# Moving the next scores to the head of the fourth unit of an attention cycle

**Trace summary.** The page is one execution under the profiler, slowest core; times in us unless marked ns, Lnnn a source line. Parts: engine busy times, 40 slices in busy tenths (PEclk is TensorE's granted clock), DMA queues, the critical chain, the costliest instruction groups (busy, mean ns, idle before and its releaser), DMA issues.

```text
span 310.5 us, 4121 instructions; the slowest of 8 cores (306.2 to 310.5 us)
## 1 busy us (share of the span) xinstructions
PE 254.0 (82%) x1284; PEld 192.3 (62%) x1284; DVE 232.5 (75%) x387; ACT 198.1 (64%) x421; POOL 168.4 (54%) x184
## 2 busy tenths in 40 slices
PE   8599779999889999899899677679947678544595
PEld 8488658777678787698687466468833235332142
DVE  1755566867666869988988996846863999997993
ACT  1565697998986789979979846440485589720000
POOL 2573345227545437776374497732683697825900
PEclk9899999999979999999999979989875998955879
DMA  6972432632542213644625435103930000000003
GB/s 165 307 201 92 126 104 78 169 101 70 143 131 68 68 34 103 183 157 121 186 77 167 130 76 182 50 0 108 298 138 0 0 0 0 1 2 0 0 0 135
DMA packets 15349, 30.82 MB, mean 99 GB/s; under 512 B 1888, under 2 KB 2016, under 8 KB 14816
## 3 DMA queue, kind: packets, MB, share of 16 engines
q1 hardware_dynamic: 15328, 30.56, 33.2%
HBM read 27.41 MB, written 1.05 MB: 92 GB/s over the span
## 4 chain that ended last, share of the span: by engine, by line
PE 51%; DVE 22%; issue 11%; ACT 8%; DMA 4%; POOL 3%; SPq 0%; DVEq 0%; POOLq 0%; ACTq 0%
PE banks L956 9%; PE banks L1034 7%; PE banks L948 7%; PE banks L1015 6%; PE banks L1133 4%; PE banks L1026 3%; DVE conv L880 3%; PE banks L1005 3%; PE banks L1027 3%; PE banks L1006 3%; DVE chunk_max L889 3%; DVE hidden L873 2%; DMA x_sb<-in_x 2%; ACT probs L558 2%; PE banks L975 2%
## 5 line engine op out<-in xcount | busy, mean ns | idle before, releaser
L434 POOL TENSOR_SCALAR probs<-probs,inv_sum 128x512 f32<-128x512 f32 x64 | 43.6, 694 | 69.4 <-DVE inv_sum L749 69.3
L558 ACT ACTIVATE probs<-banks,neg_max 128x512 f32<-128x512 f32 x64 | 43.6, 688 | 14.6 <-DVE neg_max L744 14.2
L754 DVE TENSOR_TENSOR ptL<-banks,ptH 128x512 fp32r<-128x512 f32 x64 | 41.2, 682 | 9.0 <-ACT ptH L566 8.9
L744 DVE TENSOR_REDUCE neg_max<-banks 128x2 f32<-128x1024 f32 x32 | 38.9, 1217 | 3.2 <-PE banks L1006 2.9
L1015 PE MATMUL banks<-consts,probs 128*128 128x128 f32 x256 | 37.3, 287 | 4.8 <-DVE ptL L754 4.1
L1015 PEld LDWEIGHTS banks<-consts,probs 128*128 128x128 f32 x256 | 30.8, 147 | 12.2 <-POOL probs L434 5.7
L1026 PE MATMUL banks<-ptH,vHL 128*128 128x512 f32 x64 | 26.8, 418 | 12.7 <-issue 7.6
L566 ACT CAST ptH<-banks 128x512 fp32r<-128x512 f32 x64 | 34.7, 593 | 2.7 <-PE banks L1015 2.3
L1005 PE MATMUL banks<-kHH,qHL 128*128 128x512 f32 x64 | 27.7, 432 | 0.1
L1027 PE MATMUL banks<-ptL,vHL 128*128 128x512 f32 x64 | 25.9, 405 | 0.0
L1006 PE MATMUL banks<-kL,qHL 128*128 128x512 f32 x64 | 25.6, 401 | 0.0
(11 more groups left out here) (129 smaller groups left out, 616.4 us busy)
## 6 DMA issues: line engine op xcount, KB each, us to landing
prep<-in_w SPq DMA_DIRECT2D x48, 256.0 KB, 3.4
act_out<-in_w SPq DMA_DIRECT2D x4, 1024.0 KB, 11.9
stage<-in_wk SPq DMA_DIRECT2D x8, 256.0 KB, 2.8
stage<-in_wq SPq DMA_DIRECT2D x8, 256.0 KB, 3.3
stage<-in_wv SPq DMA_DIRECT2D x8, 256.0 KB, 3.5
kHH<-kHH SPq DMA_DIRECT2D x16, 128.0 KB, 2.4
stage<-in_wo SPq DMA_DIRECT2D x8, 256.0 KB, 4.1
x_sb<-in_x SPq DMA_DIRECT2D x2, 512.0 KB, 5.8
```

The source lines that it names most:

```text
L434: pool.tensor_scalar(tile, tile, inv_sum[:, u % 2, q:q + 1], 1.0, ALU.mult, ALU.mult).then_inc(probs_done, 1)
L558: act.activation(probs[:, u % 2, q], scores[:, u % 2, q], ACT.Exp, bias=neg_max[:, u % 2, q:q + 1], accum_out=row_sum[:, u % 2, q:q + 1]). ...
L744: dve.tensor_reduce(neg_max[:, u % 2], scores[:, u % 2], AX_X, ALU.max, negate=True).then_inc(max_done, 1)
L754: dve.tensor_tensor(pt_tile(ptL, u, q), turned[:, q], pt_tile(ptH, u, q).bitcast(F32), ALU.subtract).then_inc(pt_low, 1)
```

**Starting point.**

| what | before |
|---|---|
| median time, us | 311.38 |
| profiled execution, us | 312.25 |
| its span on the slowest core, us | 310.5 |
| TensorE matmul busy, us | 254.0 (82%) |
| VectorE busy, us | 232.5 (75%) |
| ScalarE busy, us | 198.1 (64%) |
| GpSimd busy, us | 168.4 (54%) |
| granted TensorE clock, slowest core | 0.914 |

**Computes.**

```python
# per core: x, ctx are 512 x 512; H = 16 heads of DK = 64
Q, K, V = proj(layernorm(x), Wq, bq), proj(ctx, Wk, bk), proj(ctx, Wv, bv)
attn = softmax(Q @ K.T / sqrt(DK))              # per head, 512 x 512
x = x + tanh(g_xattn) * (attn @ V) @ Wo.T
x = x + tanh(g_ffn) * bit_linear(silu(conv1d(bit_linear(layernorm(x), w1))), w2)
```

**Change tried.** In the fourth unit of the cycle TensorE runs the next unit's scores ahead of the weighing and the transposes, where they stood behind both. The projection stays last. No other engine's order changes, and no instruction is added or removed.

```diff
 PE_ORDER = [
     ("turn", "score", "task"),
     ("score", "weigh", "turn"),
     ("score", "task0", "turn", "task1"),
-    ("weigh", "turn", "score", "task"),
+    ("score", "weigh", "turn", "task"),
 ]
```

**Outcome.** The edit cost 9.2% of the run time.

The changed kernel takes 340.94 us (median of six runs, 337.73 to 343.44) where the kernel before takes 311.35 us (310.28 to 312.33). The ratio is 1.092, with a 95% interval of 1.086 to 1.097. Executions more than 1.5% above the fastest of the same kernel, or with one die's clock low, are left out of every ratio; here these are two of the six, 342.83 and 343.44 us, while the median is of all six.

What follows compares the result with a forecast made beforehand. The prediction took TensorE to set the pace in the attention cycle. It took 2.2 us lost a cycle, with the order used in seven cycles, so 15.5 us, and forecast 327 us, range 320.5 to 331 us.

Steps and rivals of the forecast that it cites:

- The direction and the mechanism of the wait: Fourth unit: scores put first wait for the new Q's low half, TensorE idle 129.19 to about 133.15 us; 96% slower.
- the chain that ended last: In the attention cycle it runs almost wholly through TensorE's matmuls, with one regular pause at the weighing of the fourth unit.
- The order of the other engines: ScalarE and VectorE may deliver the Q halves earlier, at best at 132.1 us, leaving 1.5 us a cycle, 10.5 in all.
- weighing, transposes and V projection follow behind: Fourth unit, after the scores: these 2.88 us start 2.6 us later a cycle, 18 us at most over seven cycles.

**Why the prediction was wrong in size.**

The main cause of the loss (311.35 to 340.94 us) is one wait and what it does to the clock. Seven times TensorE waits for the low half of the Q that it has just projected, with no other work in front of it, and its granted clock falls to 0.50, that is 1.2 GHz: on core 2 of the profiled execution it is down when the wait ends in six of the seven cycles, and 0.6 us later in the first. The kernel before took 313.25 us in the rounds of the experiments. The wait alone, put into the old order, gave 340.52 us; the new order without it gave 308.56 us; the new order with the wait filled by other matmuls gave 326.51 us. So about half of the 29.6 us, 14 to 15 us, is the clock (340.52 - 326.51 = 14.0 us within the same rounds, though the orders differ; 340.94 - 326.51 = 14.4 us across rounds), and the rest is the wait, less the little that the order gains.

- **The direction and the mechanism of the wait were right.** The forecast read from the profile that these scores are the first readers of a Q whose low half was ready only at 133.13 us, and that weighing and transposes had covered that time. After the change the trace shows TensorE idle for 4.04 us in such a cycle, released by VectorE's low half of Q, against 3.96 us forecast. Removing just that dependence took all of the loss away (308.56 us). The forecast also put the chain that ended last almost wholly on TensorE; from 121.9 to 130.6 us, up to this weighing, it ran through ScalarE, which changes nothing in the sum.
- **The order of the other engines was right.** The forecast allowed that ScalarE and VectorE, with more slack, might deliver Q earlier, which would have left 1.5 us a cycle. They hardly did. VectorE still took the row maxima (146.43 us, 1.21 us) between the high half and the low half of Q, as before. In the kernel before (core 5) the low half was done 2.97 to 4.54 us behind the projection in the seven cycles, after the change (core 2) 2.96 to 4.54 us; only the last two cycles were quicker there, 3.45 us where it had been 3.84 us. The idle time of TensorE ahead of scores and weighings grew from 12.8 to 29.8 us, 17 us or 2.4 us a cycle, where 2.2 had been taken and 2.6 was the upper bound.
- **The step that failed was "weighing, transposes and V projection follow behind".** It carried them over with their durations from the kernel before, all at 2.4 GHz, and so 2.6 us a cycle was called the most that the change could cost. The sum had no term for the clock. Measured, on core 2 the scores and the weighing behind the wait took 4.2 to 5.3 us in each of seven cycles, 32.7 us together, at a granted clock of 0.50 to 0.64; with the wait filled they took 2.8 to 2.9 us, 19.8 us together, at 1.00. That is 12.9 us of the 14.4 us that the filling gave back. The transposes behind them are a likely part of the rest: on core 2 they still ran at 0.50 in one cycle (127.5 to 128.4 us), on the slowest core of the same profile at 0.50 to 0.59 in three.
- **Without the fall of the clock the forecast comes near.** It was 15.5 us of loss; the kernel whose TensorE stays busy through the wait lost 326.51 - 313.25 = 13.3 us. That its time is so close to the forecast 327 us is in part luck, as the kernel before was itself 1.9 us slower in those rounds than beside the changed kernel. The missing term for the clock is more than the 9.9 us by which the result lies above the end of the range, 331 us.

Rows of the kernel before could have warned. In its third cycle the pause ahead of the weighing was 1.97 to 1.99 us on every core, and behind it the clock fell on four of the eight, among them core 0 and core 5, the one that the forecast was read from (first row core 0, second row core 5; the granted clock is the third number from the end, 0.74 and 0.50):

```profile
86.00:92.50 6.50, 5.95 (x26) 5.05 (x27) 3.67 (x6) 5.74 (x13) 2.46 (x4) 0.74 0.45 130
88.10:91.10 3.00, 3.00 (x13) 2.61 (x12) 1.23 (x3) 2.93 (x8) 0.55 (x1) 0.50 0.58 171
```

The Trainium skill, in "TensorE: Matmul & The Clock Gate", Part 1 and its section "HAM oscillation", states that the low level of the clock is the default, that activity lifts it, and that a loop with a long enough wait in every turn starts each turn at the low level and pays again. The trace agrees: the stretches behind all seven waits have a mean granted clock of 0.50 to 0.64.

**What to carry to other kernels.**

Before moving a step forward on an engine, find when its newest input is written and by whom; a step that looked free because others covered its wait takes that wait along, and here it was 4 us of ScalarE and VectorE work behind the projection. Price a new pause on TensorE twice, once as idle time and once as the work behind it at half clock, which here was about as much again. If such a pause can't be avoided, work that keeps TensorE busy inside it is worth more than its own time: 14 spare matmuls a cycle, whose results nobody reads, took 14.4 us off the changed kernel. Where the moved step does not need the new input, there may be nothing to pay: here the same order, with scores that read an older Q and do not wait, took 308.56 us against 313.25 us.

**What the runs showed of the hardware.**

A pause of 3.0 to 4.7 us in an engine that had run at a clock of 1.00 for the 3 us ahead of it was followed by the low level every time in the changed kernel, in seven cycles out of seven on each of the eight cores, and likewise in the kernel with the wait alone (two of its stretches were at 0.50 throughout). Shorter pauses did it sometimes: behind those of 1.97 to 1.99 us in the third cycle of the kernel before the clock fell on four cores and stayed at 1.00 on the other four. How long the low level lasted differed from cycle to cycle on the same core: the scores and the weighing took 4.2 us behind a wait of 4.1 us, but 5.3 us behind one of 3.5 us, so the length of the pause did not set the cost. The runs of the changed kernel also spread more (337.73 to 343.44 us) than those of the kernel before (310.28 to 312.33 us); that the differing length of the slow stretches causes this was not tried.
